# Five split passes for six, and a lead of two tiles, in the experts of the last stage

### What does this kernel compute?

```python
scores = sigmoid(x @ gate_weight.T)
topk_score, topk_ids = top_k(scores.T, 256)          # per expert
xg = x[topk_ids]                                     # 16 x 256 x 192
gate = silu(einsum('ecd,efd->ecf', xg, Wg))          # f: 768
up = einsum('ecd,efd->ecf', xg, Wu)
out = einsum('ecf,edf->ecd', gate * up, Wd) * topk_score[..., None]
y = zeros((n, d)).at[topk_ids.reshape(-1)].add(out.reshape(-1, d))
return y + shared
```

### Which lines change?

Width 192 is now a block of 128 and one of 64. The block of 64 stands twice in the partitions: the low part of the rows in the first 64, the high part in the last 64, against the same weights twice. High*high and high*low of that block thus are one pass, and a part takes five passes. Gate and up run two tiles ahead of the down product, across the border between experts too, in four banks; the two halves of an expert's down product share a bank. The high parts of weights are made five tiles ahead instead of three. Rows are turned at tile 1 (was 3), places found at tile 3 (was 2). Scaling and scattering of an expert's rows move into the next expert's turn, on GpSimd before the gather. Gate and up weights of an expert become 1536 KB.

```diff
@@ expert_choice: buffers
-        xgt_high = sb("xgt_high", [C, 2, KD, CAP], F32R)
-        xgt_low = sb("xgt_low", [C, 2, KD, CAP], F32R)
-        wgu = sb("wgu", [C, 2, 2, KD, F1])
+        xgt_high = sb("xgt_high", [P, 2, 2, CAP], F32R)
+        xgt_low = sb("xgt_low", [P, 2, CAP], F32R)
+        wgu = sb("wgu", [P, 2, 2, 2, F1])
...
-        turn, pl, pg0, pg1, pd0, pd1, pd2, pd3 = m.banks
-        pgu = (pg0, pg1)
+        turn, pl, pg0, pg1, pg2, pg3, pd0, pd1 = m.banks
+        pgu, pd = (pg0, pg1, pg2, pg3), (pd0, pd1)
...
-        TURN, FIND = 3, 2
-        AHEAD = KF // 2
+        TURN, FIND = 1, 3
+        LEAD, AHEAD = 2, KF - 1
@@ GpSimd
                 def main(e, s, nxt, ahead, prev):
                     lower_weights(e, s, 5)
+                    if prev:
+                        scatter(*prev)
                     if ahead:
                         gather(*ahead)
                     if nxt:
                         lower_weights(*nxt, 1)
-                    scatter(e, s)
@@ TensorE
                     for h in range(TT):
-                        for k in range(KD):
-                            last = pe.transpose(turn[0:C, k * CAP + h * P:k * CAP + (h + 1) * P],
-                                                xg[:, s, h, k * C:(k + 1) * C], m.ident[:, :])
+                        for k, cols in enumerate((slice(0, P), slice(D - P, D))):
+                            last = pe.transpose(turn[:, k * CAP + h * P:k * CAP + (h + 1) * P],
+                                                xg[:, s, h, cols], m.ident[:, :])
...
-                    gate_up(e, s, 0)
+                    for i in range(LEAD):
+                        gate_up(e, s, i)
...
-                    over(pe, act_done, n - 1)
+                    over(pe, act_done, n - len(pgu) + 1)
...
                     for part in range(2):
-                        for k in range(KD):
-                            f = slice(i * P, (i + 1) * P)
-                            last = matmul_split(pe, pgu[i % 2][:, part * CAP:(part + 1) * CAP],
-                                                (wgu_high[:, part, k, f], wgu_low[:, part, k, f]),
-                                                (xgt_high[:, s, k, :], xgt_low[:, s, k, :]),
-                                                start=(k == 0), stop=(k == KD - 1))
+                        out = pgu[(2 * s + i) % 4][:, part * CAP:(part + 1) * CAP]
+                        pe.matmul(out, wgu_high[:, part, 0, f], xgt_high[:, s, 0, :], start=True, stop=False)
+                        pe.matmul(out, wgu_low[:, part, 0, f], xgt_high[:, s, 0, :], start=False, stop=False)
+                        pe.matmul(out, wgu_high[:, part, 0, f], xgt_low[:, s, :], start=False, stop=False)
+                        pe.matmul(out, wgu_high[:, part, 1, f], xgt_high[:, s, 1, :], start=False, stop=False)
+                        last = pe.matmul(out, wgu_low[:, part, 1, f], xgt_high[:, s, 1, :], start=False, stop=True)
...
                     for i in range(KF):
-                        if i >= 1:
-                            gate_up(e, s, i)
-                            down(e, s, i - 1)
+                        if i + LEAD < KF:
+                            gate_up(e, s, i + LEAD)
+                        elif nxt:
+                            gate_up(*nxt, i + LEAD - KF)
+                        down(e, s, i)
+                        if i == TURN and nxt:
+                            turn_in(*nxt)
                         if i == FIND and ahead:
                             find(*ahead)
-                        if i == TURN and nxt:
-                            turn_in(*nxt)
-                    if nxt:
-                        gate_up(*nxt, 0)
-                    down(e, s, KF - 1)
@@ ScalarE: the scaling of expert e's rows leaves main(e) and comes after the first tile of e + 1
+                        if i == 0 and prev:
+                            scale(*prev)
@@ VectorE: the low parts; the second half of the stacked block becomes a low part in place
-                    dve.tensor_tensor(xgt_low[:, s, :, :], turn[0:C, :].rearrange("p (k n) -> p k n", k=KD),
-                                      xgt_high[:, s, :, :], ALU.subtract).then_inc(x_split, 1)
+                    dve.tensor_tensor(xgt_low[:, s, :], turn[:, 0:CAP], xgt_high[:, s, 0, :], ALU.subtract)
+                    rest = slice(2 * P - D, P)
+                    dve.tensor_tensor(xgt_high[0:D - P, s, 1, :], turn[rest, CAP:2 * CAP], xgt_high[rest, s, 1, :],
+                                      ALU.subtract).then_inc(x_split, 1)
...
+                        if i == KF - 1 and nxt:
                             keep_ids(*nxt)
@@ host layout: the last 64 columns of each weight row stand twice
+    wgu = np.stack([wgu[..., 0:P], np.concatenate([wgu[..., P:], wgu[..., P:]], -1)], 2)
+    A["wgu"] = np.ascontiguousarray(wgu.transpose(0, 4, 1, 2, 3)).reshape(E1, P, -1)
```

More of the change, by code:

```diff
@@ L1747, in expert_choice @@
         topscore = sb("topscore", [P, 2, TT])
-        xgt_high = sb("xgt_high", [C, 2, KD, CAP], F32R)
-        xgt_low = sb("xgt_low", [C, 2, KD, CAP], F32R)
-        wgu = sb("wgu", [C, 2, 2, KD, F1])
-        wgu_high = sb("wgu_high", [C, 2, KD, F1], F32R)
-        wgu_low = sb("wgu_low", [C, 2, KD, F1], F32R)
+        xgt_high = sb("xgt_high", [P, 2, 2, CAP], F32R)
+        xgt_low = sb("xgt_low", [P, 2, CAP], F32R)
+        wgu = sb("wgu", [P, 2, 2, 2, F1])
+        wgu_high = sb("wgu_high", [P, 2, 2, F1], F32R)
+        wgu_low = sb("wgu_low", [P, 2, 2, F1], F32R)
         wd = sb("wd", [P, 2, KF, D])
@@ L1757, in expert_choice @@
         y = sb("y", [P, 2, TT, D])
-        turn, pl, pg0, pg1, pd0, pd1, pd2, pd3 = m.banks
-        pgu = (pg0, pg1)
-        ws_flat = wgu[:, 1, :, :, :].rearrange("p a k f -> p (a k f)")[:, 0:2 * KD * FS]
+        turn, pl, pg0, pg1, pg2, pg3, pd0, pd1 = m.banks
+        pgu, pd = (pg0, pg1, pg2, pg3), (pd0, pd1)
+        ws_flat = wgu[0:C, 1, :, :, :].rearrange("p a k f -> p (a k f)")[:, 0:2 * KD * FS]
         m.ws_gu = ws_flat.rearrange("p (a k f) -> p a k f", a=2, k=KD)
@@ L1947, in main @@
                         lower_weights(*nxt, 1)
-                    scatter(e, s)
-                pipeline_ahead(pool, lambda e, s: None, late, main, lambda e, s: None, E1)
+                pipeline_ahead(pool, lambda e, s: None, late, main, scatter, E1)
                 for s in range(2):
@@ L2074, in gate_up @@
                         pe.wait_ge(w_split, len(ON_DVE) * e + ON_DVE.index(i) + 1)
+                    f = slice(i * P, (i + 1) * P)
                     for part in range(2):
-                        for k in range(KD):
-                            f = slice(i * P, (i + 1) * P)
-                            last = matmul_split(pe, pgu[i % 2][:, part * CAP:(part + 1) * CAP],
-                                                (wgu_high[:, part, k, f], wgu_low[:, part, k, f]),
-                                                (xgt_high[:, s, k, :], xgt_low[:, s, k, :]),
-                                                start=(k == 0), stop=(k == KD - 1))
+                        out = pgu[(2 * s + i) % 4][:, part * CAP:(part + 1) * CAP]
[4 more added lines that the diff above has]
+                        last = pe.matmul(out, wgu_low[:, part, 1, f], xgt_high[:, s, 1, :], start=False, stop=True)
                     last.then_inc(gu_done, 1)
@@ L2089, in down @@
                     for h in range(TT):
-                        last = pe.matmul((pd0, pd1, pd2, pd3)[2 * s + h][:, 0:D], act_e[:, s, i, h * P:(h + 1) * P],
-                                         wd[:, s, i, :], start=(i == 0), stop=(i == KF - 1))
+                        last = pe.matmul(pd[s][:, h * D:(h + 1) * D], act_e[:, s, i, h * P:(h + 1) * P],
+                                         wd[:, s, i, :], start=(i == 0 and h == 0), stop=(i == KF - 1),
+                                         skip_group_check=True)
                     if i == KF - 1:
@@ L2160, in raise_x @@
                     over(act, gu_done, KF * (e - 1))
-                    act.activation(xgt_high[:, s, :, :], turn[0:C, :].rearrange("p (k n) -> p k n", k=KD),
+                    act.activation(xgt_high[:, s, :, :], turn[:, :].rearrange("p (k n) -> p k n", k=2),
                                    ACT.Copy).then_inc(x_high, 1)
@@ L2168, in main @@
                         over(act, act_done, n - 1)
-                        act.activation(silu[:, i % 2, :], pgu[i % 2][:, 0:CAP], ACT.Silu).then_inc(silu_done, 1)
+                        act.activation(silu[:, i % 2, :], pgu[(2 * s + i) % 4][:, 0:CAP], ACT.Silu).then_inc(silu_done, 1)
                         if i == TURN and nxt:
@@ L2175, in main, with scale @@
                             raise_weights(*nxt, i + AHEAD - KF)
+                        if i == 0 and prev:
+                            scale(*prev)
+                def scale(e, s):
                     if isinstance(e, int) and e == 0:
@@ L2183, in main @@
```

(11 more changed lines are left out.)

### What does the profiler show before the change?

How to read it: one execution, slowest core, us unless ns; L and a number is a source line. 1 busy time by engine, 2 the same in 40 slices (tenths; PEclk the granted TensorE clock), 3 DMA queues, 4 the chain that set the end, 5 groups by cost and what they waited for, 6 DMA issues and landing times. The chain is left out here.

```text
span 1130.8 us, 20516 instructions
## 1 busy us (share of the span) xinstructions
PE 966.3 (85%) x6950; PEld 856.9 (76%) x6950; DVE 695.3 (61%) x1718; ACT 430.3 (38%) x881; POOL 298.1 (26%) x267
## 2 busy tenths in 40 slices
PE   3568777699999995899999999838997998999995
PEld 3345544599999995688888888727786988988894
DVE  2455565566666665458778788546765556556551
ACT  2334544222222222466665556403111444444442
POOL 4311110200000002112222333111001466667762
PEclk9688898599999997799999999865999999999998
DMA  4973241000000000000000000012202466666661
GB/s 109 231 189 82 63 105 22 1 1 1 2 1 0 1 1 1 1 1 1 1 1 1 0 0 2 1 35 72 88 21 75 95 143 148 154 136 138 136 137 14
DMA packets 27769, 62.48 MB, mean 55 GB/s; under 512 B 7930, under 2 KB 19994, under 8 KB 25882
## 3 DMA queue, kind: packets, MB, share of 16 engines
q1 hardware_dynamic: 20794, 53.53, 18.8%
q0 software_dynamic: 6912, 8.13, 4.6%
HBM read 50.50 MB, written 11.14 MB: 55 GB/s over the span
## 5 line engine op out<-in xcount | busy, mean ns | idle before, releaser
L120 PE MATMUL bank<-ec_xgt_high,ec_wgu_high 96*128 96x256 f32 x384 | 121.0, 315 | 2.5 <-DVE ec_xgt_low L2368 2.5
L182 POOL TENSOR_TENSOR rstd<-vareps,neg_half 128x2 f32<-128x2 f32 x32 | 26.9, 840 | 322.0 <-DVE vareps L160 321.9
L618 DVE SCALAR_TENSOR_TENSOR ta_sq<-ta_sq,causal 128x512 f32<-128x512 f32 x96 | 67.0, 707 | 72.1 <-ACT ta_sq L530 70.6
L761 PE MATMUL bank<-w,re_hid 96*128 96x192 f32 x576 | 107.9, 331 | 2.9 <-DVE re_hid L916 2.4
L120 PE MATMUL bank<-ec_xgt_high,ec_wgu_low 96*128 96x256 f32 x384 | 109.5, 285 | 0.0
L120 PE MATMUL bank<-ec_xgt_low,ec_wgu_high 96*128 96x256 f32 x384 | 109.3, 285 | 0.0
L1929 POOL DMA_INDIRECT out<-ec_y,ec_ids x32 | 87.1, 2722 | 69.2 <-ACT ec_y L2184 64.3
L809 ACT ACTIVATE re_relu<-bank 96x512 f32<-96x512 f32 x72 | 42.7, 593 | 151.1 <-PE bank L120 149.0
L761 PEld LDWEIGHTS bank<-w,re_hid 96*128 96x128 f32 x576 | 93.8, 192 | 5.2 <-DVE re_hid L916 4.3
L2090 PE MATMUL bank<-ec_wd,ec_act_e 128*128 128x192 f32 x384 | 81.9, 335 | 17.6 <-DVE ec_act_e L2385 17.6
L120 PE MATMUL bank<-re_x_high,re_w_high 96*96 96x256 f32 x288 | 91.1, 316 | 0.0
(11 more groups left out here) (250 smaller groups left out, 2513.7 us busy)
## 6 DMA issues: line engine op xcount, KB each, us to landing
ec_wgu<-in_wgu SPq DMA_DIRECT2D x16, 1152.0 KB, 7.6
ec_wd<-in_wd SPq DMA_DIRECT2D x16, 576.0 KB, 3.7
qk_parts<-ta_parts SPq DMA_DIRECT2D x8, 576.0 KB
ta_ks<-qk_parts SPq DMA_DIRECT2D x48, 96.0 KB, 4.5
w<-in_w SPq DMA_DIRECT2D x2, 1296.0 KB, 11.2
ta_qs<-qk_parts SPq DMA_DIRECT2D x8, 288.0 KB, 3.8
ta_qs<-qk_parts SPq DMA_DIRECT2D x8, 192.0 KB, 4.2
xrows<-xn SPq DMA_DIRECT2D x8, 192.0 KB, 2.0
```

Source lines behind the costliest of these rows:

```text
L120: last = pe.matmul(out, lhs[a], rhs[b], start=(start and i == 0), stop=(stop and i == 2))
L182: pool.tensor_tensor(m.rstd[:, s, :], m.vareps[:, s, :], m.neg_half[:, 0:TT], ALU.pow).then_inc(self.root, 1)
L618: dve.scalar_tensor_tensor(out=one, in0=one, scalar=1.0, in1=m.causal[:, :, :], op0=ALU.add, op1=ALU.mult).then_inc(weighted, 1)
L761: last = pe.matmul(pproj[(i + s) % 2][:, t * D:(t + 1) * D], hid[:, (i + s) % 2, c, t * P:(t + 1) * P], m.w2[:, ORDER[i], c, :], start=(c ...
```

### How long did it take before?

| | |
|---|---|
| median time | 1133.36 us |
| profiled execution: time, span | 1132.67 us, 1130.8 us |
| busy share TensorE, VectorE, ScalarE, GpSimd | 85%, 61%, 38%, 26% |
| 960 to 1020 us (experts): busy TensorE, VectorE, ScalarE, GpSimd | 55.72, 36.32, 25.12, 41.06 us of 60 |
| the same: granted TensorE clock, DMA share, rate | 1.00, 0.64, 145 GB/s |
| 850 to 1050 us: TensorE idle before the down product, waiting for VectorE's product L2385 | 13.2 us |
| mean of one: high part of weights L2151, low part on VectorE L2364, on GpSimd L1935 | 622, 682, 1531 ns |
| mean of one: silu L2169, product L2385, one-hot L2309, high part of rows L2161 | 383, 415, 2280, 593 ns |
| weights of an expert: gate and up, down | 1152 KB, 576 KB |

### What was predicted before the run?

TensorE in a loop with GpSimd was to set a likeliest period of 14.7 us: 13 experts give 4 to 5 us, the last two 4 more, starting the first takes back about 3. Predicted 1127 us, range 1106 to 1143.

### Faster or slower?

The edit cost 5.5% of the run time.

The kernel got slower: 1191.78 us median (1186.29 to 1198.11) against 1133.52. The ratio on record is 1.055 (95% interval 1.052 to 1.058); the two medians alone give 1.051. The prediction was 1127 us, range 1106 to 1143.

What follows compares the result with a forecast made beforehand.

Steps and rivals of the forecast that it cites:

- this very loop: GpSimd's order with TensorE: search, place numbers, gathers, lowering of tile 1, gate and up; 4.2 us against 1.85 of TensorE work.
- a hole of 2.4: TensorE's wait per expert for GpSimd to lower the next expert's tile 1, putting back 2.4 us.
- place numbers ready: First term from the end of the search to lowered weights: place numbers take 0.35 us.
- until the first gather starts: Second term of that path: the start on GpSimd, behind the place numbers, takes 0.3 us.
- two gathers: Third term: GpSimd's two gathers take 2.3 us, read from the trace before, 964.88 to 967.17 us.
- lowering tile 1 on GpSimd: Last term: lowering the next expert's tile 1 weights, behind the gather of the expert after, takes 1.29 us.
- the 14.7: Likeliest period per expert in us, expected 14.4 to 15.1; 13 experts give 4 to 5 us.
- TensorE's own work, put at 11.9: Time per expert if TensorE alone set the pace, about 11.9 us, some 50 us less in all; not expected.
- The rival: Strongest way to slower: 1.33 times larger loads, or scatters, reach into the loop; period 15.7, 1143 us; slower had chance 0.22.
- The five passes: TensorE drops 12 of 72 passes per expert at 0.12 us each, 1.4 us; the stacked pass costs the same.
- The turned rows: ScalarE copies turned rows with TensorE only one tile away, then 0.42 us on VectorE: up to 0.7 us more.

### Why was the prediction wrong?

**The main cause, shown.** Issuing gate and up two tiles ahead, together with the search for place numbers one tile later, made a loop of TensorE, VectorE and GpSimd: search, place numbers, gather, lowering of the next expert's tile 1 on GpSimd, gate and up of that tile on TensorE, and on to the next search. In TensorE's work the loop closed by more than two settings suggest: before the change 8.7 us of it lay between the end of the search and gate and up of that tile (961.27 to 970.00), after it 2.1 (1028.36 to 1030.46), since the search also moved from behind the second down product of an expert to behind the fourth. TensorE stood 4.86 us in it in the period shown (2.9 to 5.0 over all experts), and the period rose to 20.5 us, the kernel from 1133.5 to 1191.8. With GpSimd's two steps exchanged, so that tile 1 is lowered before the gather, and nothing else altered, the kernel took 1118.5 us instead of 1191.8. With only the search one tile earlier it took 1125.6, with only the lead one tile shorter 1131.4.

**The loop was seen and its sum was too small.** The prediction named this very loop, and that TensorE would wait in it, but gave it 4.2 us from search to lowered weights and 1.85 us of work beside it, a hole of 2.4. It measured 7.0, 2.1 and 4.9. This is the step that failed: the loop's own terms were too small, and a hole was charged at its length alone, without the half clock behind it. Term by term:

| from the end of the search | predicted | measured |
|---|---|---|
| place numbers ready | 0.35 us | 0.35 us |
| until the first gather starts | 0.3 | 0.98 (1028.70 to 1029.68) |
| two gathers | 2.3 | 4.3 (1029.68 to 1033.98) |
| lowering tile 1 on GpSimd | 1.29 | 1.28 |

The start was read wrongly from the trace before. The 0.3 us stands there only as the gap between the two gathers. Ahead of the first one GpSimd was idle 0.46 us, but that counts from the end of its own lowering; from the place numbers (cast ended at 963.90) to the gather (964.88) it was 0.98 us already. Here the error was to take the idle time of an engine for the latency of what released it.

**The gathers were priced alone and run in company.** The prediction took 2.3 us from the trace before, where the one-hot comparison ran elsewhere. After, VectorE catches up on its list just when the place numbers come, and its one-hot (1030.84 to 1033.13) lies over the second gather, which takes 2.46 us and ends 0.85 after the one-hot. The first gather takes 1.54 us instead of 1.01, beside a low part of weights on VectorE that starts 0.03 us before it. In the kernel with tile 1 lowered first it is the same: one-hot to 1014.26, gather to 1015.10, 2.96 us long. The trace before already had such a case: a scatter that started at 956.88 beside a low part and the one-hot behind it on VectorE (956.76 to 959.73) took 4.36 us, the next one 1.57. With the comparison moved behind VectorE's product of tile 1 the second gather took 0.97. Which of the two starts first matters. For the next expert of the changed kernel the one-hot started 0.18 us after the second gather:

```profile
1051.50 0.97 POOL L1915 DMA_INDIRECT ec_xg<-xrows,ec_gather_ids  x1 [0.30 <-issue]
...
1051.68 2.29 DVE L2316 TENSOR_TENSOR ec_onehot<-ec_iota,ec_place 128x2048 bf16<-128x2048 bf16 x1
```

The gather kept its 0.97 us, and GpSimd's lowering behind it took 2.61 instead of 1.28, so the hole was still 4.17. The Trainium skill, "SBUF — State Buffer", section "SBUF: two separate sides", describes a port pair shared by VectorE and GpSimd that whichever starts first holds as an exclusive lock for its whole instruction, and DMAs issued by GpSimd that wait because their descriptors can't be written meanwhile. The traces agree in this: every second gather that started 0.07 us or more into the one-hot ended 0.81 to 0.85 us behind it. That the port is the reason no run here shows by itself.

**The half clock was not thought of.** The prediction had holes cost their own length. After the 4.86 us the granted clock is 0.50 (1.2 GHz), passes start 0.21 us apart instead of 0.12 and a down product takes 1.28 us instead of 0.65, about 2 us per expert. With the hole filled by 40 idle matmuls the clock stayed at 1.00 and the kernel was 26 us faster, 1165.7, which is 2.0 for each of 13 periods. In the trace before, the waits of about 1 us left the clock at 1.00; so did those of 1.4 to 1.5 us with the shorter lead and with the earlier search. The Trainium skill, "TensorE: Matmul & The Clock Gate", Part 1, says the clock has these two levels and falls when the engine has been idle; the stretches here agree.

**Put together,** in the period shown: the start is 0.7 longer and the gathers 2.0, with 0.25 us more work beside them, so the hole is 2.5 us longer than predicted; the clock costs 2.0, and a down product's wait for its activation is 1.07 where the 14.7 has 0.4. That makes 5.1 us on top of the 14.7, 19.8 of the 20.5 measured. The remaining 0.7 is mostly TensorE's own work, put at 11.9: with only the search one tile earlier the period is 15.07 us with waits of 1.48 and 1.07, which leaves 12.5. The shares don't add like independent costs: opening the loop by one tile (1.85 us), with the search one tile earlier, gave 5.4 us per expert, because the gather got free of the one-hot and the clock stayed up.

**The rival was the right direction with the wrong cause.** The prediction's way to a slower kernel was larger loads or scatters reaching into the loop, at 1143 us. GpSimd was long done with the scatters (second one to 1023.87, gather from 1029.68), and from 960 to 1140 us nobody waited for the loads of weights.

**The five passes.** That each pass dropped is worth 0.12 us of TensorE is true, and it gained nothing: with tile 1 lowered before the gather, a sixth pass per part put back took the kernel from 1118.5 to 1119.9 us, within their spread, though TensorE did 5 us more work in every 60. With five passes the way from search over gather (5.5 us to landing, the second gather slowed to 3 us by the one-hot) to the turn of the rows binds; with six, the one-hot starts just after the gather, which takes 0.97, and TensorE itself binds. So it isn't shown that the passes are worth nothing once the gather is free of the one-hot.

**The turned rows.** The wait of a down product for ScalarE's copy of the turned rows was predicted at up to 0.7 us and is 1.07: VectorE's low part of weights (from 1024.29, 0.69 us) stands before the product, which the sum left out.

**Left open.** How much of the 12 us (1118.5 against 1130.6 measured beside it) that the kernel with tile 1 lowered first gains on the one before comes from the lead and how much from the other moves wasn't separated. The one-hot was moved in one way only, behind a low part, which made a new hole of 3.35 us and a kernel of 1202.4 us; whether a cleaner place would speed up the kernel with tile 1 lowered first wasn't tried.

### What carries over to other kernels?

When work is issued earlier, its inputs are needed earlier: for every wait of the moved instruction, write down the path back to the same engine and compare it with the work that still lies beside it. Take a latency from the event that releases to the start, never from the idle time of an engine that was busy until just before. A closed loop with a hole of several us is charged more than its length, by the clock behind it and by neighbours that bunch up in front of it, so a single tile of slack, or two exchanged steps on the slowest partner, can be worth more than the sixth of the passes saved. And when an edit that adds work costs nothing, look at whether it also moved a neighbour, before calling the work free.

### What did the runs show of the hardware?

- A wait of 4.86 us on TensorE was followed by some 4.5 us at a granted clock of 0.50; 40 idle bf16 matmuls in its place kept it at 1.00 and made the kernel 26 us faster with more work. Waits of 1.36 and 1.48 us left it at 1.00; behind one of 3.35 us (the one-hot comparison put later) it was 0.50 from 1013 to 1015 us.
- An indirect gather on GpSimd started 0.84 to 0.99 us after the end of the cast that released it, mostly 0.98, in both kernels, whether GpSimd was idle or had been lowering weights. It took 0.95 to 1.02 us, but 2.4 to 3.1 when a one-hot comparison of 2.29 us on VectorE had started 0.07 us or more before it.
- It goes the other way too: with the search earlier, VectorE's copy of two place numbers, 0.17 us in the changed kernel, took 2.69 (1013.02 to 1015.71) beside GpSimd's lowering (1013.17 to 1015.68).
